# A vision tower on eight cores: seven slots for the input tiles, and the tables cut into more transfers

### What does this kernel compute?

```python
h = layernorm(patches(x) @ W.T + b) * ln_w + ln_b          # 196 tokens of 192 an image
h = h + attention(layernorm(h))      # 12 heads of 16; q, k, v, the scores and the result fake-quantised
t = layernorm(h)
p = softmax((t @ enc_w + enc_b) @ sw_w + sw_b)             # the router, 8 experts
e = argmax(p)
h = h + max(p) * (gelu(t @ w1[e] + b1[e]) @ w2[e] + b2[e])
```

### Which lines change?

The ring for input tiles gets seven slots. The room for it comes from the second half of the hidden layer's buffer, which now lies over the ring. The small table comes in four transfers (token bias; layernorm weights; the identity with the scales; all else), the last of them behind the expert weights. The attention weights come as two transfers, those of the projection behind one more tile. Each reader waits for its own part: the turns and the scales for the identity's, the router's product and the experts' bias for the last one, the projection's rounding for the projection weights. The order of the work on the engines stays.

```diff
-X_RING, Y_RING, ... = 5, 4, ...
+X_RING, Y_RING, ... = 7, 4, ...
...
-    "load_tile": [3, 5, 6, 7, 9, 10, 11, 12, 14, 16, 17],
-    "load_small": [4, 8],
-    "load_attention": [13],
-    "load_experts": [15],
+    "load_tile": [3, 6, 7, 8, 10, 11, 12, 13, 15, 19, 20],
+    "load_small": [4, 5, 9, 18],
+    "load_attention": [14],
+    "load_project": [16],
+    "load_experts": [17],
...
-PIECES = [("tok_b", EMBED), ("ln_w", EMBED), ("ln_b", EMBED), ("halfneg", 1), ("ident", TT),
+PIECES = [("tok_b", EMBED), ("halfneg", 1), ("ln_w", EMBED), ("ln_b", EMBED), ("ident", TT),
           ("ramp", EXPERTS), ("bound", 6), ("part", 3), ("scal", 5), ("b1", FC), ("sw_b", EXPERTS),
           ("enc_a", 128), ("enc_b", 128), ("sw_w", EXPERTS), ("enc_bias", 1), ("b2", EMBED)]
-FIRST_PIECES = 4
+PIECE_ENDS = (2, 4, 9, 16)
...
-RAW_Q, RAW_ALL = 8 * EMBED, 8 * EMBED + 2 * FF
+RAW_Q, RAW_P, RAW_ALL = 6 * EMBED, 8 * EMBED, 8 * EMBED + 2 * FF
...
-        hid_all = sb("hid_all", [128, 2 * FC * PART_TOK], f32)
-        hid = hid_all[:, :].rearrange("p (r m c) -> p r m c", r=2, m=FC)
+        hid_all = sb("hid_all", [128, FC * PART_TOK], f32)
+        hid = [hid_all[:, :].rearrange("p (m c) -> p m c", m=FC),
+               x_sb[:, :, :, :].rearrange("p a b c -> p (a b c)")[:, 0:FC * PART_TOK].rearrange("p (m c) -> p m c", m=FC)]
...
-                cols = slice(0, SMALL_FIRST) if n == 0 else slice(SMALL_FIRST, SMALL)
-                sync.dma_start(small_sb[:, cols], small[:, cols]).then_inc(small_rest_in if n else small_first_in, 16)
+                cols = slice(SMALL_CUTS[n], SMALL_CUTS[n + 1])
+                sync.dma_start(small_sb[:, cols], small[:, cols]).then_inc(small_in[n], 16)
...
+            def load_project(_):
+
+                sync.dma_start(h1_all[:, RAW_Q:RAW_P], raw[:, RAW_Q:RAW_P]).then_inc(raw_p_in, 16)
+
             def load_experts(_):
 
-                sync.dma_start(h1_all[:, RAW_Q:RAW_ALL], raw[:, RAW_Q:RAW_ALL]).then_inc(raw_w_in, 16)
+                sync.dma_start(h1_all[:, RAW_P:RAW_ALL], raw[:, RAW_P:RAW_ALL]).then_inc(raw_w_in, 16)
...
```

More of the change, by code:

```diff
@@ L42 @@
 RELU_BY_ACT = [u for u in range(QUADS * IMAGES) if u not in RELU_BY_DVE]
-X_RING, Y_RING, N_RING, O_RING, P_RING, V_RING, PSUM_RING = 5, 4, 4, 3, 6, 4, 4
+X_RING, Y_RING, N_RING, O_RING, P_RING, V_RING, PSUM_RING = 7, 4, 4, 3, 6, 4, 4
 WARMS = 6
@@ L51 @@
 FILL = {
-    ('embed', 1): 6, ('embed', 2): 1, ('turn2', 4): 1, ('rows', 9): 1, ('turn2', 5): 4,
-    ('turn2', 6): 1, ('project', 2): 2, ('heads', 4): 1, ('turn3', 1): 1, ('scores', 16): 3,
+    ('embed', 1): 6, ('embed', 2): 1, ('turn2', 4): 1, ('rows', 9): 1, ('project', 2): 2,
+    ('turn2', 5): 4, ('turn2', 6): 1, ('heads', 4): 1, ('turn3', 1): 1, ('scores', 16): 3,
     ('logits', 0): 2, ('spread', 0): 3, ('turn3', 3): 1,
@@ L129 @@
 SMALL = sum(w for _, w in PIECES)
-SMALL_FIRST = sum(w for _, w in PIECES[:FIRST_PIECES])
+SMALL_CUTS = [0] + [sum(w for _, w in PIECES[:n]) for n in PIECE_ENDS]
 RAW = {"q_a": (0, 3 * EMBED), "q_b": (3 * EMBED, 3 * EMBED), "p_a": (6 * EMBED, EMBED), "p_b": (7 * EMBED, EMBED),
        "w1_a": (8 * EMBED, FF), "w1_b": (8 * EMBED + FF, FF)}
-RAW_Q, RAW_ALL = 8 * EMBED, 8 * EMBED + 2 * FF
+RAW_Q, RAW_P, RAW_ALL = 6 * EMBED, 8 * EMBED, 8 * EMBED + 2 * FF
 def constants():
@@ L359, in vit_tower_kernel @@
         x_in = [sem(f"x_in{t}") for t in range(NT)]
-        small_first_in, small_rest_in = sem("small_first_in"), sem("small_rest_in")
-        raw_q_in, raw_w_in = sem("raw_q_in"), sem("raw_w_in")
+        tok_b_in, ln_in, ident_in, small_rest_in = (sem(n) for n in ("tok_b_in", "ln_in", "ident_in", "small_rest_in"))
+        small_in = [tok_b_in, ln_in, ident_in, small_rest_in]
+        raw_q_in, raw_p_in, raw_w_in = sem("raw_q_in"), sem("raw_p_in"), sem("raw_w_in")
         zeroed = sem("zeroed")
@@ L465, in _ @@
             do = {"load_small": load_small, "load_tile": lambda n: load_tile(n + 2), "load_attention": load_attention,
-                  "load_experts": load_experts}
+                  "load_project": load_project, "load_experts": load_experts}
             for kind, n in order(*do):
@@ L540, in turn @@
                 if kind == 1 and g == 0:
-                    pe.wait_ge(small_rest_in, 16)
+                    pe.wait_ge(ident_in, 16)
                 ps, at = bank_of(name, g), 0
@@ L689, in down @@
                 for m in range(FC):
-                    last = pe.matmul(dst, hid[:, p % 2, m, cols], w2_sb[:, m], start=False, stop=m == FC - 1)
+                    last = pe.matmul(dst, hid[p % 2][:, m, cols], w2_sb[:, m], start=False, stop=m == FC - 1)
                 last.then_inc(down_made, 1)
@@ L713, in round_p @@
             def round_p(n):
-                act.wait_ge(raw_q_in, 16)
+                act.wait_ge(raw_p_in, 16)
                 act.wait_ge(set_dve, SET_SCALES)
@@ L798, in gelu @@
                     act.wait_ge(down_made, PARTS[p - 2][-1] + 1)
+                if m == 0 and p == 1:
+                    act.wait_ge(embedded, NT)
                 width = part_cols(p).stop - part_cols(p).start
-                act.activation(hid[:, p % 2, m, 0:width], bank_of("up", i)[:, 0:width], ACT.Gelu,
+                act.activation(hid[p % 2][:, m, 0:width], bank_of("up", i)[:, 0:width], ACT.Gelu,
                                bias=piece("b1")[:, m:m + 1]).then_inc(gelu_out, 1)
@@ L821, in _ @@
             pool.memset(v_pad[:, :, :, :, :], 0.0).then_inc(zeroed, 1)
-            pool.wait_ge(small_first_in, 16)
+            pool.wait_ge(tok_b_in, 16)
             def rstd(k, t):
@@ L898, in set_scales @@
             def set_scales(n):
-                dve.wait_ge(small_rest_in, 16)
+                dve.wait_ge(ident_in, 16)
                 scal = piece("scal")
@@ L929, in set_b2 @@
             def set_b2(n):
+                dve.wait_ge(small_rest_in, 16)
                 src, part = piece("b2", 24), piece("part", 24)
@@ L947, in biased @@
                 if t == 0:
-                    dve.wait_ge(small_first_in, 16)
+                    dve.wait_ge(tok_b_in, 16)
                 dve.wait_ge(embedded, t + 1)
@@ L964, in weighted @@
             def weighted(t):
+                if t == 0:
+                    dve.wait_ge(ln_in, 16)
                 dve.wait_ge(dve_mv[0], t + 1)
```

### Where does the old version spend its time?

One profiled execution on the slowest core, in us unless ns is written; L12 is line 12 of the kernel. 1 busy time (PEld: TensorE's weight loads), 2 busy tenths in 40 slices (PEclk: granted clock), 3 DMA queues, 4 the chain that ended last, 5 costly groups with the idle time before them and its releaser, 6 DMA issues.

```text
span 130.6 us, 3042 instructions; the slowest of 8 cores (129.0 to 130.6 us)
## 1 busy us (share of the span) xinstructions
PE 124.6 (95%) x1085; PEld 105.6 (81%) x1085; DVE 95.3 (73%) x348; ACT 73.0 (56%) x119; POOL 84.9 (65%) x119
## 2 busy tenths in 40 slices
PE   5999999999999999698999999999999999999992
PEld 2457999998999977586787779687999999999991
DVE  2003899759997999999999999998897548841231
ACT  4000000077847899799999995999741770263100
POOL 8980598639697939179355975994978715994000
PEclk9999999888899999999999999999999999999999
DMA  4999769994000000000000000000010000200121
GB/s 121 227 280 332 243 184 234 296 297 165 0 5 0 3 0 5 0 5 5 0 0 0 5 0 0 5 0 3 9 33 31 30 0 5 90 0 27 33 65 60
DMA packets 4542, 9.13 MB, mean 70 GB/s; under 512 B 520, under 2 KB 2088, under 8 KB 4528
## 3 DMA queue, kind: packets, MB, share of 16 engines
q1 hardware_dynamic: 4528, 8.95, 22.9%
HBM read 7.74 MB, written 1.20 MB: 68 GB/s over the span
## 4 chain that ended last, share of the span: by engine, by line
PE 79%; DVE 9%; DMA 7%; issue 3%; SPq 1%
PE ring_ps L534 19%; PE ring_ps L556 15%; PE ring_ps L690 13%; PE ring_ps L678 12%; DMA x_sb<-in_x 7%; PE scores_ps L601 4%; PE ring_ps L617 3%; PE ring_ps L487 3%; PE ring_ps L548 3%; PE ring_ps L549 2%; DVE prob L1039 2%; DVE y L968 1%; PE ring_ps L650 1%; PE ring_ps L688 1%; PE ring_ps L651 1%
## 5 line engine op out<-in xcount | busy, mean ns | idle before, releaser
L782 ACT ACTIVATE relu<-scores_ps,c_prob 98x1568 uint16<-98x1568 f32 x24 | 37.7, 1570 | 5.8 <-PE scores_ps L601 5.6
L828 POOL TENSOR_TENSOR rs<-mv,small_sb 128x1 f32<-128x1 f32 (+1 forms) x39 | 24.9, 643 | 20.0 <-DVE mv L962 20.0
L848 POOL TENSOR_TENSOR expd<-econst,below 128x8 f32<-128x8 f32 x13 | 21.6, 1685 | 5.9 <-DVE below L1079 5.9
L534 PE MATMUL ring_ps<-first_sb,x_sb 128*128 128x192 f32 x132 | 24.6, 346 | 0.1
L534 PEld LDWEIGHTS ring_ps<-first_sb,x_sb 128*128 128x128 f32 x132 | 22.8, 201 | 1.1 <-DMA x_sb<-in_x 0.8
L690 PE MATMUL ring_ps<-w_sb,hid_all 128*128 128x192 f32 x104 | 19.0, 330 | 0.0
L800 ACT ACTIVATE hid_all<-ring_ps,small_sb 128x384 f32<-128x384 f32 (+1 forms) x16 | 9.3, 593 | 14.6 <-PE ring_ps L678 14.6
L690 PEld LDWEIGHTS ring_ps<-w_sb,hid_all 128*128 128x128 f32 x104 | 16.6, 191 | 0.3
L1039 DVE TENSOR_SCALAR prob<-relu 98x1568 bf16<-98x1568 uint16 x24 | 14.6, 618 | 0.7 <-ACT relu L782 0.5
L710 ACT ACTIVATE wq_hi_a<-h_all 128x576 fp32r<-128x576 f32 x1 | 0.7, 684 | 24.7 <-DMA h_all<-in_raw 24.7
L952 DVE TENSOR_TENSOR y<-ring_ps,small_sb 128x192 f32<-128x192 f32 (+1 forms) x13 | 4.4, 347 | 11.8 <-DMA small_sb<-in_small 10.0
(11 more groups left out here) (156 smaller groups left out, 323.2 us busy)
## 6 DMA issues: line engine op xcount, KB each, us to landing
x_sb<-in_x SPq DMA_DIRECT2D x11, 384.0 KB, 9.2
out<-out_sb SPq DMA_DIRECT2D x12, 96.0 KB, 1.7
first_sb<-in_first SPq DMA_DIRECT2D x3, 352.0 KB, 5.1
h_all<-in_raw SPq DMA_DIRECT2D x1, 768.0 KB, 8.9
h_all<-in_raw SPq DMA_DIRECT2D x1, 512.0 KB
w_sb<-in_w SPq DMA_DIRECT2D x1, 384.0 KB
small_sb<-in_small SPq DMA_DIRECT2D x1, 309.5 KB, 9.9
small_sb<-in_small SPq DMA_DIRECT2D x1, 288.5 KB, 9.4
```

The source lines that it names most:

```text
L534: last = pe.matmul(dst, x_sb[:, t % X_RING, j, :], we_of(j), start=j == 0, stop=j == KC - 1)
L782: act.activation(relu16[:, u % 2], scores_ps[0:KEYS, :, 0:2 * SEQ], ACT.Relu, scale=c_prob[0:KEYS, :]).then_inc(relu_out, 1)
L828: pool.tensor_tensor(rs[k][rows, t], mv[k][rows, t, 1:2], piece("halfneg")[rows], ALU.pow).then_inc(pool_rs[k], 1)
L848: pool.tensor_tensor(expd[:, t], econst[:, :], below[:, t], ALU.pow).then_inc(pool_exp, 1)
```

### How long did it take before?

| | |
|---|---|
| median of three timed runs | 135.5 us (133.83 to 147.01) |
| the profiled execution | 132.41 us, span 130.6 us |
| busy: TensorE, VectorE, GpSimd, ScalarE | 124.6, 95.3, 84.9, 73.0 us |
| chain that ended last | PE 79%, DVE 9%, DMA 7%, issue 3% |
| read from HBM, written | 7.74 MB, 1.20 MB |

### Did it help?

Change in run time: +1.1%.

The changed kernel takes 135.17 us (median of 20 runs, 133.59 to 136.45), the kernel before 134.87 us beside it. The ratio is 1.0109, with a 95% interval of 1.0071 to 1.0148: a little slower, within 2%. By the median of before that is 0.0109 x 134.87 = 1.5 us. Every ratio here is taken between the fast executions of the two kernels alone (16 of the 20 of the changed kernel; left out are those clearly longer than the kernel's fastest and those with one die behind the other), so it is not the quotient of the medians. The profiled execution took 135.21 us, with a span of 133.4 us on its slowest core, number 5. Of the 2.8 us by which this span exceeds the one of before, 1.3 us stand ahead of the end of the last VectorE instruction (129.79 us, before 128.50 us) and 1.5 us behind it, while the last results are stored; what lengthened that last stretch in this execution stays open.

A forecast was written before the change was run, and what follows sets the result against it. The prediction took TensorE as the bound where the change acts. It summed -0.7 us from earlier loads and +1.1 us of waiting for the table to +0.4 us, and gave 135.6 us, between 132.4 and 138.2 us.

The forecast's parts named there:

- a gain of 0.7 us from earlier loads: On TensorE's path: about 0.3 us at the first attention products plus 0.4 us from a shorter stop at 53.45 us.
- a wait of 1.1 us for the late table: At the router's product: TensorE arrives at 27.29 us, the table's end lands at 28.0 to 29.0 us.
- the two forces: On TensorE's path: 0.7 us gained by earlier loads, against about 1.1 us waiting for the small table's last part.
- its own sum: Whole kernel: -0.7 + 1.1 = +0.4 us, called nearly nothing, with 135.6 us predicted.
- the time at which TensorE asks for the table: At the router's product, two turns after the seven embeds: 27.29 us, read from the profile before.
- about 3 us were estimated: Attention weights, landing at 26.9 us before: the smaller transfer lands about 3 us earlier once the queue's slot waits go.
- the wait in front of the first attention product: First products at 31.13 us: 0.29 us lost before, removed when rounding the attention weights leaves their path.
- The smaller term: TensorE's one long stop, 1.18 us at 53.45 us: may shrink by perhaps 0.4 us as VectorE is free sooner.
- The other side: Table lands before TensorE asks, products no longer wait, stop at 53.45 us goes: kernel loses 1.5 us, takes 134.0 us.

### Why was the prediction right in its outcome, and wrong in its terms?

The prediction was 135.6 us and "within 2%", by a gain of 0.7 us from earlier loads against a wait of 1.1 us for the late table. The time, 135.17 us with a ratio of 1.0109, lies inside its range, and the two forces were the right ones. But both were sized at under half of what they measured, and a third, the half clock behind the wait, was not in the sum. That the errors nearly cancelled is luck. As an estimate from the runs below, -2.7 us for the earlier loads, +2.3 us for the wait and +1.7 us for the half clock make +1.3 us, beside 1.5 us by the ratio. The stated 135.6 us also does not follow from its own sum, since 135.5 us before and 0.4 us make 135.9 us.

**The main cause.** The change makes TensorE wait, in its fixed order, at the router's product for the last part of the small table, which now comes behind all weights. With that part alone issued ahead of the attention weights, and all else as changed, the kernel took 130.34 us, a ratio to the kernel before of 0.9753 (0.9667 to 0.9839) in place of 1.0109. The placing of one transfer of 234.5 KB thus costs 1.0109 / 0.9753 = 1.036, or 3.6%, and hides a gain of 2.5%. Of the 4.8 us between the two medians, the wait and the half clock behind it explain 2.34 + 1.65 = 4.0 us on the slowest core; the rest was not traced.

**The wait was named and too small.** The estimate was an issue at 19 us and a landing at 28.0 to 29.0 us; the trace has 18.43 and 28.6 us. But the wait was put at 1.1 us and measured 2.34 us on the slowest core, 1.0 to 2.3 us over the eight. The step that failed is the other end: the time at which TensorE asks for the table, taken as 27.29 us from the profile before. That execution ran at a granted clock of 0.81 from about 21.6 us on. In the changed kernel the clock was 1.00 there, the last turn began at 26.11 us, and TensorE stood at the router's product some 0.9 us sooner. The Trainium skill, page "TensorE: Matmul & The Clock Gate", Part 1 ("The HAM clock gate"), tells of a third state of the clock, 13/16, which a peak-current limit sets for a whole die. The trace agrees: 0.81, on the cores of both dies. No profile of the changed kernel or of an experiment shows a stretch at 0.81, though the same products ran there on all eight cores, so a time priced in such a stretch need not be met again.

**The half clock behind the wait was not in the sum.** On five of eight cores the clock fell to 0.50 behind the pause, from about 30.7 to 34 us on the slowest, which cost 1.65 us between the router's product and the first scores (6.82 us against 5.17 us on a core whose clock stayed). With nine idle products put into the pause, and the table as late, the clock stayed at 1.00 there on every core of the profile, the stretch took 5.2 us on all of them, and the kernel took 133.61 us, a ratio of 1.0014 (0.9944 to 1.0083). Over all executions 6 of 80 cores then had a mean clock below 0.99, with the pause left empty 115 of 160. So it was TensorE standing still, and not the transfers, that brought the fall. The Trainium skill, page "TensorE: Matmul & The Clock Gate", Part 1 ("The HAM clock gate"), gives 1.2 GHz as the clock of an idle TensorE. The trace agrees with the level: 0.50 of 2.4 GHz. Since the time is that of the slowest core, it is enough that one of eight falls.

**The gain of the earlier loads was sized at 0.7 us and is about four times that.** With the table in time, seven slots instead of five took the ratio from 0.9953 to 0.9753, that is 2.0% or 2.7 us. The attention weights landed 4.2 us earlier in the changed kernel (their rounding starts at 22.72 instead of 26.93 us), where about 3 us were estimated. The step that failed took the wait in front of the first attention product, 0.29 us in the profile before, for all that late weights cost. At a clock of 0.81 TensorE came late itself, and so hid most of it. With five slots, the table in time and the clock at 1.00 it waited 1.92 us there for the weights' low half and 1.13 us for the first keys; the low half was ready at 31.06 us and the first attention product started at 31.16 us, in the profile before at 31.03 and 31.13 us. With seven slots and the table in time both waits were gone on the slowest core. The smaller term, 0.4 us from a shorter stop of 1.18 us in front of the heads, did not come: the stop measured 1.17 us after. It is 1.17 to 1.19 us on every core of every profile here, early loads or late, and a VectorE subtraction ends it; what would move that was not tried.

**The other side.** The strongest way to a faster kernel, that the table lands before TensorE asks for it, was priced at 134.0 us, with the stop in front of the heads gone. The table in time, made by moving the one transfer, took 130.34 us, with that stop still there.

That seven tiles in flight slow the other loads, and so cost the time, is ruled out: with five slots and the table still late the kernel took 139.24 us, a ratio of 1.0406 (1.0284 to 1.0529), with waits of 4.4 to 6.2 us at the router's product. The loads did take a little longer with seven slots (attention weights 9.5 against 8.5 us from issue to landing, both with the table in time), but they were issued 3.7 us sooner.

### What carries over to other kernels?

When a transfer is moved back in a queue, look up every engine that reads it, and place it by the first reader in a fixed order; the router's product was a few small products and held up all that stood behind it. Add to such a wait what the clock does after it, because a pause of 1.4 to 2.3 us could cost another 1.65 us at half clock, and filling the pause and avoiding it are two different gains. Before a wait in a profile is priced, look at the granted clock of that stretch: a slow engine hides the lateness of what it waits for.

### What was not expected of the hardware?

A pause of TensorE of 1.4 us was followed by a fall of the clock to 0.50 on one core, while one of 2.0 us on another core of the same execution was followed by none. With the table's end moved ahead, and so without this pause, all eight cores ran at a mean granted clock of 0.998 or more in four of four executions, and the times lay within 0.3 us of each other (130.2 to 130.49 us). The spans of single cores stand in steps by that clock: over the 16 executions of the changed kernel that its ratio is taken from, the 35 spans at 0.994 or more average 129.4 us, the 71 at about 0.987 average 131.4 us, and the 22 at about 0.974 average 133.1 us. The slowest of the eight cores sets the time of the kernel.
